# Expert stage of a graph network in a new node order, its first group prepared in the layer before

**Profiler page.** The page is one execution under the profiler, slowest core; times in us unless marked ns, Lnnn a source line. Parts: engine busy times, 40 slices in busy tenths (PEclk is TensorE's granted clock), DMA queues, the critical chain, the costliest instruction groups (busy, mean ns, idle before and its releaser), DMA issues. The chain is left out here.

```text
span 1737.8 us, 25862 instructions
## 1 busy us (share of the span) xinstructions
PE 1573.0 (91%) x8426; PEld 1289.7 (74%) x8426; DVE 1079.0 (62%) x2311; ACT 647.0 (37%) x1113; POOL 706.9 (41%) x810
## 2 busy tenths in 40 slices
PE   7788569999999993799999948999999999999999
PEld 4443347777777892689999946888888887888788
DVE  5575448777777663666767525566656665665664
ACT  5454225555454541242232204234323432343332
POOL 7334278655566203161231024443444344334430
PEclk9899669999999995799999978999999999999999
DMA  9723012222222513133232142533453344335431
GB/s 271 172 75 92 22 44 75 74 74 71 70 73 75 92 51 104 55 99 111 91 118 91 55 148 75 179 110 118 148 169 109 118 160 157 109 118 165 152 109 64
DMA packets 100018, 185.19 MB, mean 107 GB/s; under 512 B 28112, under 2 KB 59138, under 8 KB 99828
## 3 DMA queue, kind: packets, MB, share of 16 engines
q1 hardware_dynamic: 78836, 105.47, 18.5%
q0 software_dynamic: 21120, 78.93, 16.1%
HBM read 121.54 MB, written 62.81 MB: 106 GB/s over the span
## 5 line engine op out<-in xcount | busy, mean ns | idle before, releaser
L2034 PE MATMUL f_p_row<-w1s,f_hs 128*128 128x384 f32 x1422 | 285.3, 340 | 0.1
L1181 PE MATMUL a_p_h<-a_xt,w1s 128*128 128x512 f32 (+1 forms) x1080 | 274.3, 405 | 0.0
L1589 PE MATMUL b_p_row<-w2s,b_xt 128*128 128x384 f32 x1440 | 273.2, 345 | 0.0
L2018 PE MATMUL f_p_h<-f_xt,w1s 128*128 128x512 f32 (+1 forms) x1080 | 263.6, 395 | 0.0
L1589 PEld LDWEIGHTS b_p_row<-w2s,b_xt 128*128 128x128 f32 x1440 | 254.6, 192 | 6.5 <-issue 6.3
L2034 PEld LDWEIGHTS f_p_row<-w1s,f_hs 128*128 128x128 f32 x1422 | 250.8, 188 | 0.4 <-DVE f_hs L1923 0.4
L1181 PEld LDWEIGHTS a_p_h<-a_xt,w1s 128*128 128x128 f32 x1080 | 204.4, 197 | 38.7 <-issue 2.0
L2018 PEld LDWEIGHTS f_p_h<-f_xt,w1s 128*128 128x128 f32 x1080 | 199.6, 188 | 43.9
L1740 POOL DMA_INDIRECT wraw<-layer,f_stage x80 | 86.3, 1078 | 224.7 <-PE f_p_t L1980 222.2
L1865 DVE TENSOR_TENSOR f_xt<-f_p_t,f_xt 128x384 fp32r<-128x384 f32 x158 | 87.5, 554 | 112.2 <-ACT f_xt L1778 112.0
L1752 POOL TENSOR_TENSOR f_x<-f_x,wraw 128x768 f32<-128x768 f32 x76 | 138.9, 1838 | 24.2 <-DMA f_x<-in_x_dram 23.9
(11 more groups left out here) (309 smaller groups left out, 2626.8 us busy)
## 6 DMA issues: line engine op xcount, KB each, us to landing
f_x<-in_x_dram SPq DMA_DIRECT2D x80, 384.0 KB, 5.4
out_dram<-f_res SPq DMA_DIRECT2D x79, 384.0 KB, 5.8
layer<-b_rows SPq DMA_DIRECT2D x40, 384.0 KB, 2.3
layer<-a_rows SPq DMA_DIRECT2D x50, 256.0 KB, 3.2
layer<-a_rows SPq DMA_DIRECT2D x10, 260.0 KB, 3.1
o_key<-in_dst_dram SPq DMA_DIRECT2D x1, 2500.0 KB, 15.0
o_both<-in_L_gnn_W_dram SPq DMA_DIRECT2D x6, 384.0 KB, 5.0
wraw<-in_L_gnn_W_dram SPq DMA_DIRECT2D x8, 288.0 KB, 39.8
```

Of the source, the lines that this page charges most:

```text
L1181: mm = pe.matmul(out, lhs(x), rhs(y), start=start and i == 0, stop=stop and i == 2, skip_group_check=True)
L1589: mm = pe.matmul(ROW[u % 4][:, 0:HALF], xt[:, w, x, kk, t * P:(t + 1) * P], w2s[:, y, kk, h * HALF:(h + 1) * HALF], start=kk == 0 and i == ...
L2018: mm = pe.matmul(H[(w + m) % 2][:, 0:n], s["f1"][:, x, kk, m * P:(m + 1) * P], xt[:, w, y, kk, 0:n], start=kk == 0 and i == 0, stop=kk == ...
L2034: mm = pe.matmul(ROW[u % 3][:, 0:HALF], hs[:, x, m, t * P:(t + 1) * P], s["f2"][:, y, m, cols], start=False, stop=m == FC - 1 and i == 2, ...
```

**Starting point.**

| what | before |
|---|---|
| median of three runs | 1741.87 us |
| profiled execution: time, span | 1739.57 us, 1737.8 us |
| TensorE matmul busy | 1573.0 us, 91% |
| VectorE busy | 1079.0 us, 62% |
| GpSimd busy | 706.9 us, 41% |
| ScalarE busy | 647.0 us, 37% |
| mean granted TensorE clock | 0.941 |
| TensorE busy from 1000 to 1030 us, from 1030 to 1060 us | 19.05 of 30.00, 12.54 of 30.00 |
| granted clock in these two stretches | 0.88, 0.55 |
| TensorE busy from 1300 to 1700 us (expert stage) | 388.84 of 400.00 |
| GpSimd busy from 1300 to 1700 us | 163.63 of 400.00 |

**Task.**

```python
def gat_layer(x, W, a_src, a_dst, bias, src, dst, heads, out_c, concat):
    h = (x @ W).reshape(n, heads, out_c)
    e = leaky_relu(al_s[src] + al_d[dst], 0.2)      # al_s, al_d: h times a_src, a_dst
    ex = exp(e - segment_max(e, dst)[dst])
    alpha = ex / (segment_sum(ex, dst)[dst] + 1e-16)
    out = segment_sum(h[src] * alpha[:, :, None], dst)
    return out + bias
...
h = elu(gat_layer(x, W1, ..., heads=8, out_c=96))
out = gat_layer(h, W2, ..., heads=1, out_c=768)     # _L0_gnn_ref
...
scores = softmax(xf @ gate_w)                       # _L0_ffn_ref, 8 experts, 2 chosen
topk_w, topk_idx = top_k(scores, 2)                 # weights normalised
h = gelu(einsum('nd,edh->enh', xf, w1) + b1)        # 768 -> 48 for each expert
y = einsum('enh,ehd->end', h, w2) + b2
out = einsum('ne,end->nd', combine, y)
...
x = x + _L0_gnn_ref(layernorm(x), edge_index, ...)
x = x + _L0_ffn_ref(layernorm(x)[None], ...)[0]
```

**Modification.** The nodes get a rank: those without edges first, then the others. At the start of layer 2 VectorE and TensorE compute it from `pnode` (a scan along the partitions by a product with a triangle, one along the free axis), and GpSimd scatters pairs (node, slot) to a table in DRAM by rank, 14 columns ahead of the loop and 11 in each of its six bodies. The last groups of layer 2 load the table back. The expert stage takes its groups in the order of rank: GpSimd gathers the rows of x and scatters the rows of the output by the table's node numbers, each by an indirect transfer. In the first 8 groups (4096 nodes without edges) no row of layer 2 is gathered and the bias is added from SBUF; the other 12 groups gather them as before. Group 0 is gathered, summed, normalised and turned in layer 2's last three groups, and the constants of the expert stage are loaded there too. To make room, the tiles of the expert stage share memory with those of layer 2.

```diff
+ISOLATED = 8
+FIRST_PLACED, LOOP_PLACED = 14, 11
...
+    f["xt"] = k.sb("xt", [P, 2, 2, KC, GE], F32R)
+    f["x1"] = [s["raw"][:, 0:TG, 0:D], None]
+    f["res"] = s["raw"][:, TG:2 * TG, 0:D]
+    f["raw"] = s["wraw"][:, 0:TG, :]
+    f["bias"] = k.sb("bias", [P, D])
+    f["table"] = k.sb("table", [P, HB, 2], I32)
...
+def deviations(pool, f, r, u):
+
+    rstd, nmr, mv, ln_const = f["rstd"], f["nmr"], f["mv"], f["ln_const"]
+    pool.wait_ge(f["mvr"], r + 1)
+    pool.tensor_tensor(rstd[:, u, :], mv[:, u, :, 1], ln_const[:, 2:4], ALU.add)
+    pool.tensor_tensor(nmr[:, u, :], mv[:, u, :, 0], ln_const[:, 4:6], ALU.mult).then_inc(f["vv"], 1)
+    pool.wait_ge(f["vv"], r + 1)
+    pool.tensor_tensor(rstd[:, u, :], rstd[:, u, :], ln_const[:, 0:2], ALU.pow).then_inc(f["pw"], 1)
+    pool.wait_ge(f["pw"], r + 1)
+    pool.tensor_tensor(nmr[:, u, :], nmr[:, u, :], rstd[:, u, :], ALU.mult).then_inc(f["ln"], 1)
...
+            def place(at, rows):
+                pool.indirect_dma_start(d["by_rank"], bass.IndirectOffsetOnAxis(ap=at, axis=0), rows, None).then_inc(s["placed"], 16)
...
+            pool.wait_ge(ranked, 1)
+            for t in range(FIRST_PLACED):
+                place(rank[:, t:t + 1], node[:, t, :])
             gather(2, 0)
...
+                if not isinstance(g, int):
+                    carried_wait(pool, passed_p, s["placed"], 16 * LOOP_PLACED * g + 16 * (FIRST_PLACED - LOOP_PLACED))
+                    pool.tensor_copy(at_rank[:], rank[:, bass.ds(LOOP_PLACED * g + FIRST_PLACED - LOOP_PLACED, LOOP_PLACED)])
+                    pool.tensor_copy(at_node[:], node[:, bass.ds(LOOP_PLACED * g + FIRST_PLACED - LOOP_PLACED, LOOP_PLACED), :]
+                                     ).then_inc(at_staged, 1)
+                    carried_wait(pool, passed_p, at_staged, g)
+                    for j in range(LOOP_PLACED):
+                        place(at_rank[:, j:j + 1], at_node[:, j, :])
+                if isinstance(g, int) and g == EG - 3:
+                    pool.wait_ge(f["table_in"][0], 16)
+                    pool.wait_ge(turned, 6 * (EG - 1))
+                    for t in range(TG):
+                        pool.indirect_dma_start(f["x1"][0][:, t, :], None, a["x"],
+                                                bass.IndirectOffsetOnAxis(ap=f["table"][:, t, 0:1], axis=0)).then_inc(f["x_in"][0][t], 16)
+                if isinstance(g, int) and g == EG - 2:
+                    deviations(pool, f, 0, 0)
+                    deviations(pool, f, 1, 1)
...
+            def table_load(n, c0, c1, r0):
+                sp.dma_start(f["table"][:, c0:c1, :], d["by_rank"][r0:r0 + (c1 - c0) * P, :].rearrange("(t p) c -> p t c", p=P),
+                             allow_slow_non_contiguous=True).then_inc(f["table_in"][n], 16)
+
             def body(g, w, nxt, chain):
                 if chain:
                     mask_load(g + 2, w)
+                if isinstance(g, int) and g == EG - 3:
+                    sp.wait_ge(s["placed"], 16 * HB)
+                    table_load(0, 0, 2 * TG, 0)
+                if isinstance(g, int) and g == EG - 2:
+                    table_load(1, 2 * TG, (NG - 1) * TG, 2 * GE)
+                    table_load(1, (NG - 1) * TG, (NG - 1) * TG + LAST_T, N - LAST_T * P)
+                    table_load(1, (NG - 1) * TG + LAST_T, NG * TG, N - GE)
                 for t in range(TG):
                     sp.wait_ge(row_out, 8 * g + 2 * t + 2)
                     sp.dma_start(d["layer2"][bass.ds(g * GE + t * P, P), :], rows[:, t % 2, :]).then_inc(st[t % 2], 16)
...
+            def token_normalise(t):
+                act.wait_ge(f["ln"], t // 2 + 1)
+                act.wait_ge(ffn_lo, 1)
+                act.activation(f["raw"][:, t, :], f["x1"][0][:, t, :], ACT.Identity, bias=f["nmr"][:, t // 2, t % 2:t % 2 + 1],
+                               scale=f["rstd"][:, t // 2, t % 2:t % 2 + 1]).then_inc(f["normed"], 1)
+
+            def token_high(h):
+                act.wait_ge(f["turned"], h + 1)
+                act.wait_ge(unit_done, 8 * (EG - 1))
+                act.activation(xt[:, 0, 0, 3 * (h % 2):3 * (h % 2) + 3, (h // 2) * P:(h // 2 + 1) * P],
+                               T[h % 2][:, 0:3 * P].rearrange("p (k j) -> p k j", k=3), ACT.Copy).then_inc(f["hi_out"], 1)
...
+                        if u == 7:
+                            for t in range(TG):
+                                token_normalise(t)
+                    if isinstance(g, int) and g == EG - 1:
+                        token_high(u)
...
+            def token_moments(u):
+                for n in range(2):
+                    t = 2 * u + n
+                    dve.wait_ge(f["x_in"][0][t], 16)
+                    dve.tensor_tensor(f["x1"][0][:, t, :], f["x1"][0][:, t, :], bias[:], ALU.add).then_inc(f["added"], 1)
+                    dve.wait_ge(f["added"], t + 1)
+                    for h in range(2):
+                        ins = dve.bn_stats(f["stats"][:, u, n, h, :], f["x1"][0][:, t, h * HALF:(h + 1) * HALF])
+                ins.then_inc(f["stat"], 1)
+                dve.wait_ge(f["stat"], u + 1)
+                dve.bn_aggr(f["mv"][:, u, 0, :], f["stats"][:, u, 0, :, :])
+                dve.bn_aggr(f["mv"][:, u, 1, :], f["stats"][:, u, 1, :, :]).then_inc(f["mvr"], 1)
+
+            def token_low(h):
+                dve.wait_ge(f["hi_out"], h + 1)
+                v = xt[:, 0, :, 3 * (h % 2):3 * (h % 2) + 3, (h // 2) * P:(h // 2 + 1) * P]
+                dve.tensor_tensor(v[:, 1], T[h % 2][:, 0:3 * P].rearrange("p (k j) -> p k j", k=3), v[:, 0].bitcast(F32),
+                                  ALU.subtract).then_inc(f["lo_out"], 1)
...
+            dve.tensor_tensor_scan(upto, ones[:], s["ident"][:], agg[:, 0, GE - 1:GE], ALU.mult, ALU.add)
+            dve.tensor_copy(node[:, :, 1], s["pnode"][:])
+            dve.tensor_copy(index, node[:, :, 0])
+            dve.tensor_scalar(equal, s["pnode"][:], float(EP), None, ALU.is_equal).then_inc(order, 1)
...
+            dve.tensor_tensor(place, apart, others, ALU.add).then_inc(order, 1)
+            dve.wait_ge(order, 9)
+            dve.tensor_copy(rank[:], place).then_inc(ranked, 1)
+            dve.wait_ge(ranked, 1)
...
+                    if isinstance(g, int) and g == EG - 2 and u in (2, 5):
+                        if u == 2:
+                            expert_constants()
+                        token_moments(u // 3)
+                    if isinstance(g, int) and g == EG - 1:
+                        token_low(u)
...
+            def token_turn(h):
+                pe.wait_ge(f["normed"], h // 2 + 1)
+                pe.wait_ge(agg_done, 6 * EG)
+                wait(pe, f["lo_out"], h - 1)
+                for kk in range(3):
+                    mm = pe.transpose(T[h % 2][:, kk * P:(kk + 1) * P],
+                                      f["raw"][:, h // 2, (3 * (h % 2) + kk) * P:(3 * (h % 2) + kk + 1) * P], s["ident"][:])
+                mm.then_inc(f["turned"], 1)
+
+            pe.wait_ge(order, 2)
+            pe.matmul(LG[:, 0:HB], agg[:, 0, 0:P], agg[:, 1, P:P + HB], start=True, stop=True)
+            pe.matmul(LG[:, P:P + HB], ones[:], agg[:, 1, P:P + HB], start=True, stop=True).then_inc(counted, 1)
+            pe.wait_ge(ranked, 1)
...
+                    if isinstance(g, int) and g == EG - 1:
+                        token_turn(u)
...
-            def load(G, W, t):
-                sp.dma_start(x1[:, W, t, :], a["x"][rows_of(G, t), :]).then_inc(x_in[W][t], 16)
...
-                for t in range(tiles_in(g)):
-                    sp.wait_ge(row_out, 8 * g + 2 * t + 2)
-                    if more:
-                        load(g + 2, w, t)
-                    sp.dma_start(out[rows_of(g, t), :], res[:, t, :]).then_inc(st[t], 16)
...
+            def row_store(W, t):
+                pool.indirect_dma_start(out, bass.IndirectOffsetOnAxis(ap=target[:, W, t:t + 1], axis=0), res[:, t, :],
+                                        None).then_inc(st[t], 16)
+
+            def group(G, W, alone):
+                first = isinstance(G, int) and G < 2
                 wait(pool, ln, 2 * G)
-                pool.tensor_copy(stage[:, W, :], s["pnode"][:, bass.ds(TG * G, TG)]).then_inc(staged, 1)
-
-                def gather(tiles):
-                    for t in tiles:
-                        wait(pool, turned, 8 * G - 8 + 2 * t + 2)
-                        carried_wait(pool, passed_p, staged, G + 1)
+                if not (isinstance(G, int) and G < 4):
+                    for t in range(TG):
+                        carried_wait(pool, passed_p, st[t], 16 * G - 48)
+                if not first:
+                    pool.tensor_copy(target[:, W, :], table[:, bass.ds(TG * G - 2 * TG, TG), 0])
+                pool.tensor_copy(stage[:, W, :, :], table[:, bass.ds(TG * G, TG), :]).then_inc(staged, 1)
+                carried_wait(pool, passed_p, staged, G)
+
+                def tile_in(t):
+                    if not first:
```

(169 more changed lines are left out.)

132 lines of the change are left out of this document (56 added, 76 removed).

**Estimate beforehand.** TensorE was taken to set the pace except for one hole between layer 2 and the expert stage. Terms: 1741.9 - 21 + 30 = about 1751, stated as 1752 us; range 1722 to 1784.

**Outcome.** Run time went up by 2.6%.

The changed kernel takes 1788.73 us (median of 4 runs, 1780.90 to 1801.11) against 1746.36 us before in the same comparison: a ratio of 1.0255 (1.0243 by the two medians), 95% interval 1.0211 to 1.0299, so it is slower by 2.6%. The forecast was 1752 us, with 1722 to 1784. The four executions of the changed kernel range over 20 us, and their mean granted clock goes with it: 0.940 in the fastest, which is the profiled one, 0.927 in the slowest.

A forecast was written before the change was run, and what follows sets the result against it.

The forecast's parts named there:

- 2.5 us for each of twelve groups, 30 us: Expert-stage groups with edges: indirect row transfers in GpSimd's queue delay sums and gelu; 2.5 us lost per group after slack.
- strongest way to slower: Groups with edges: transfers cost 1078 ns plus the pause, each of 12 loses 4.5 us, 1775 us; chance of slower overall 0.36.
- the claim that layer 2 would carry the new work for 3 us of transposes: Inside layer 2: turning group 0 there adds 24 transposes, put at 3 us.
- The ranking did hide: Start of layer 2: the ranking hides behind layer 2's first gathers; no time counted.
- whether the scatters fit in GpSimd's idle time: Layer 2: the ranking's 80 scatters fit in GpSimd's idle time there.
- The end: End of the kernel: 1 us counted as lost, alongside group 1's late row fetch.
- The closing of the hole: Between layer 2 and expert stage: first hidden product starts near 1030 instead of 1057.83, 28 us earlier.
- the late fetch of group 1's rows: First expert group: group 1's rows are fetched later than their first use wants, counted as 6 us.
- The groups without edges: Expert-stage groups without edges: eight transfers each, losing about nothing.

**Why the prediction was wrong.**

The forecast was 1752 us, no clear change, within 1722 to 1784; measured were 1788.73 us, 2.6% more than before. The profiled spans differ by 41.4 us where the forecast had 9.

**The main cause of the slowdown, 34.0 of these 41.4 us, is the number of row transfers issued in GpSimd's queue, and it was forecast.** Loads and stores of rows went from SyncE's queue to GpSimd's as indirect transfers, so that in the groups with edges twelve of them, at about 0.98 us and a pause of 0.30 us each, stand among the sums and the deviations that the next group waits for. The forecast had 2.5 us for each of twelve groups, 30 us; the trace shows 37.25 us a step against 34.42 before. That the size came so near is in part luck: TensorE was idle for 22.7 us more, and its products took 11.3 us longer at a granted clock of 0.98 instead of 1.00, for which the forecast had no term. It is the issues and not the bytes: with an eighth of the bytes moved by as many transfers the step stayed at 37.49 us; with the four stores of a group on SyncE and eight transfers left it was 36.14; and with all row loads and stores back on SyncE, and the loads of constants moved as below, it was 34.44 and the kernel took 1733.71 us. The Trainium skill, "DMA: Bandwidth & Descriptors", section "SWDGE vs HWDGE vs iDMA", says that descriptors of GpSimd's transfers are computed in software on its cores, those of SyncE's in hardware. The traces fit that, though they don't show who computes a descriptor: 0.97 to 1.0 us of GpSimd's time for an issue, whether its rows are 3 KB or pairs of 8 bytes (985 ns), and 0.34 us on SyncE for a plain load. The forecast's strongest way to slower, issues of 1.08 us and 4.5 us lost in each group (1775 us), is not what happened: the issues were shorter and a group lost 2.8 us.

**The step that failed most is the claim that layer 2 would carry the new work for 3 us of transposes.** Layer 2 grew by 21.0 us. The ranking did hide: VectorE ended it near 667.3 us, ten before the first logits. What did not hide is order in SyncE's queue. The loads of the expert stage's constants stood behind a memset of GpSimd and ahead of the next group's mask; TensorE waited 9.06 us, and with these loads moved to a later group that step fell from 42.43 to 32.97 us (and the last groups lost 3.8 us of it again). The load of the table stood behind the last of 80 scatters and ahead of the stores of rows; TensorE waited 4.99 us. The forecast asked whether the scatters fit in GpSimd's idle time (they do: the five steps in the middle of layer 2, which hold most of them, took 153.9 us, and 154.5 before) and not who waits for the last of them. To this come group 0's moments in VectorE's queue (a wait of 2.25 us), the transposes themselves (the last eight units, each the products of half the columns of a tile, grew by 0.36 us each, 2.9 us in all, so this term was right) and products at a granted clock of 0.96 instead of 1.00 from the tenth group's logits to the last rows.

**The end was mis-sized:** 1 us was counted, 10.2 us were lost. The time from VectorE's last sum to the end went from 2.8 to 13.0 us. The last data has landed 10 us before the end; then a DRAIN at the end of GpSimd's block takes 9.12 us. Where SyncE made the last stores, GpSimd's DRAIN was long over and the end took 2.9 us. Why the DRAIN takes that long isn't shown.

**The closing of the hole was right.** The hole between the stages shrank by 32.4 us, from 38.7 to 6.3 us as the products see it, against some 31 in the forecast. Group 0's step lost 8.5 us instead of 6, by the late fetch of group 1's rows that the forecast named. The groups without edges lost 2.6 us in all where about nothing was counted.

Of the 32 us between the forecast and the traces, 18 are layer 2, 9 the end, 4 the steps with edges; the rest nearly cancels.

**One experiment gave less than expected.** With the stores of the later groups alone on SyncE the kernel took 1763.16 us where about 1752 was expected: the step fell by 1.1 us a group, not by the 2.25 that the issues alone would give, since the second sum then waited 2.06 us for its rows of layer 2. Behind the limit by issues stands one by landing, which the changed kernel doesn't reach.

What stays open: how the 11.3 us of longer products divide among single stalls; why, in the profile with all row loads and stores back on SyncE, five steps of layer 2 ran at a granted clock of 0.94 where the changed kernel had 1.00 with the same waits, so that layer 2 took 361.3 us there and not the 355.6 that it took with the constants alone moved; and whether another order of GpSimd's issues (the layer's rows ahead of the stores) would win back part of the 34 us, which was not tried.

**What to carry to other kernels.**

Before moving plain transfers to an engine that also computes on the path, count its issues between the event that frees the tile and the result that the next group waits for: here twelve at about 1.28 us each, and an eighth of the bytes changed nothing. When work is hosted in an earlier stage, ask of every queue what now stands ahead of what: a queue that waits for a far event holds all that comes behind it, and two such waits cost TensorE 14 us here. Set what hosting gives against what it takes next door: the closed hole of 32 us was nearly paid for by layer 2 and group 0's step (29.5 us), before the new order of the rows took 47 us more in the groups and at the end.

**What the runs showed of the hardware that was not expected.**

A kernel in which GpSimd issues the last store, an indirect one, ends 13.0 us after VectorE's last sum (the same in two further kernels); 9.12 us of that, in all three, are a DRAIN at the end of GpSimd's block, after the last data has landed. Where SyncE issues the last store the time is 2.8 to 2.9 us, and SyncE's own DRAIN takes 0.01 us.

A short wait of TensorE can cost more than its length. In one step with edges it waited 1.69 us for the weights and 1.21 us for gelu, and the nine products behind took 3.35 us, which take 2.30 us in the kernel before. The windows view of the changed kernel for this stretch (last columns: granted clock, DMA share, GB/s):

```profile
1499.20:1502.60 3.40, 3.34 (x10) 2.68 (x11) 2.21 (x6) 1.98 (x4) 1.98 (x2) 0.66 0.00 0
```

The granted clock of 0.66 says that part of the stretch ran at 1.2 and not at 2.4 GHz; from 1480 to 1498 us, which takes in the first of the two waits, it was 1.00.

The same short wait does not always cost clock. In each of five steps of layer 2 TensorE waits about 0.9 us for VectorE's running sum. The granted clock over these steps was 1.00 in the kernel before, in the changed kernel and in the one with the constants moved, and 0.94 in the one with all rows directly by SyncE, whose instructions there are the same as with the constants moved: its products took 159.65 us instead of 150.30.
